# Turning eight second-layer logit units to [token, slot] in a soft mixture-of-experts and attention kernel

## What was changed

In layer 1 the eight units of the second slot half and the last two token groups are made as [token, slot]: one unit is a token tile against the 512 slots of the half. Their dispatch steps (n = 24 to 31) need no transposes; the high and low parts are made from the exponentials themselves. The maximum and the sum over tokens now lie across partitions: an elementwise running maximum and a running sum over the eight tiles (VectorE), each turned by four transposes and reduced, and the shift of the exponential is spread to a row by four more transposes, copied by ScalarE, and added to each of the eight units by VectorE. The maximum of the second half moves from the end of the logits to dispatch step 4, its sums from step 27 to step 29.

```diff
+def turned_unit(layer, sc, g):
+    return layer == 1 and sc >= HC and g >= OWN_G
+
+def turned_step(layer, n):
+    return layer == 1 and n >= NT + OWN_G * GT
...
-        if u in half_end:
+        if u in half_end and (layer, half_end.index(u)) != (1, 1):
             steps.append(("slot_max", layer, half_end.index(u)))
...
+        if layer == 1 and n == 4:
+            steps += [("far_turn", layer), ("slot_max", layer, 1)]
+        if layer == 1 and n == 6:
+            steps.append(("far_spread", layer))
+        if layer == 1 and 9 <= n < 9 + 2 * GT:
+            steps.append(("far_shift", layer, n - 9))
+        if layer == 1 and NT + 6 <= n < NT + 5 + 2 * GT:
+            steps.append(("far_add", layer, n - NT - 5))
+        if layer == 1 and n == ND - 3:
+            steps.append(("far_total", layer))
-        if n in (NT - 5, ND - 5):
+        if n in (NT - 5, ND - (5 if layer == 0 else 3)):
             steps.append(("slot_sums", layer, n // NT))
...
 # VectorE
         def token_max_of(f, u):
             sc, g = ORDER[f][u]
             dve.wait_ge(logit_out, f * UNITS + u + 1)
+            if turned_unit(f, sc, g):
+                d = (g - OWN_G) * GT + sc - HC
+                if d >= 2:
+                    dve.wait_ge(far_step, d - 1)
+                if d:
+                    first = lt[:, OWN_G, HC, :] if d == 1 else far_acc[:, :]
+                    dve.tensor_tensor(far_acc[:, :], first, lt[:, g, sc, :], ALU.max).then_inc(far_step, 1)
+                return
             dve.tensor_reduce(gmax[:, sc, g:g + 1], lt[:, g, sc, :], AX_X, ALU.max).then_inc(token_max, 1)
...
         def slot_max(f, h):
             half = slice(h * HC, (h + 1) * HC)
-            dve.wait_ge(token_max, f * UNITS + HALF_AT[f][h])
+            groups = slice(0, NG)
+            if (f, h) == (1, 1):
+                groups = slice(0, OWN_G + 1)
+                dve.wait_ge(far_turned, 1)
+                dve.tensor_reduce(far_top[:, :], tr_banks[1][:, :].rearrange("p (c t) -> p c t", t=P), AX_X, ALU.max).then_inc(far_step, 1)
+                dve.wait_ge(far_step, FAR_TOP)
+                dve.tensor_tensor(gmax[:, half, OWN_G], far_top[:, :], slot_shift[:, half], ALU.add).then_inc(far_step, 1)
+                dve.wait_ge(far_step, FAR_TOP + 1)
+                dve.wait_ge(token_max, 2 * UNITS - 2 * GT)
+            else:
+                dve.wait_ge(token_max, f * UNITS + HALF_AT[f][h])
             if f:
                 dve.wait_ge(exp_done, f * NSC * NG)
-            dve.tensor_reduce(neg_max[:, half], gmax[:, half, :], AX_X, ALU.max, negate=True).then_inc(half_max, 1)
+            dve.tensor_reduce(neg_max[:, half], gmax[:, half, groups], AX_X, ALU.max, negate=True).then_inc(half_max, 1)
+            if (f, h) == (1, 1):
+                dve.wait_ge(half_max, half_count(1, 1))
+                dve.tensor_tensor(far_neg[:, :], neg_max[:, half], slot_shift[:, half], ALU.add).then_inc(far_step, 1)
+
+        def far_shift(f, d):
+            g, c = OWN_G + d // GT, HC + d % GT
+            dve.wait_ge(far_rows_out, 1)
+            dve.tensor_tensor(lt[:, g, c, :], lt[:, g, c, :], far_rows[:, :], ALU.add).then_inc(far_step, 1)
+
+        def far_add(f, d):
+            e = lambda d: et[(d // GT) % 2][:, d % GT, :]
+            dve.wait_ge(exp_done, 2 * UNITS - 2 * GT + d + 1)
+            if d >= 2:
+                dve.wait_ge(far_step, FAR_SHIFTED + d - 1)
+            dve.tensor_tensor(far_acc[:, :], e(0) if d == 1 else far_acc[:, :], e(d), ALU.add).then_inc(far_step, 1)
+
+        def far_total(f):
+            dve.wait_ge(far_turned, 3)
+            dve.tensor_reduce(gsum[:, HC:NSC, OWN_G], v_banks[0][:, :].rearrange("p (c t) -> p c t", t=P), AX_X, ALU.add).then_inc(far_step, 1)
 
         def exp_transpose(f, n):
...
-            dve.tensor_tensor(ep_lo[n % 2][:, :], v_banks[n % 2][:, :], rd(ep_hi[n % 2][:, :]), ALU.subtract).then_inc(e_lo_done, 1)
+            e = et[n // GT % 2][:, n % GT, :] if turned_step(f, n) else v_banks[n % 2][:, :]
+            dve.tensor_tensor(ep_lo[n % 2][:, :], e, rd(ep_hi[n % 2][:, :]), ALU.subtract).then_inc(e_lo_done, 1)
...
 # ScalarE
+            if turned_unit(f, sc, g):
+                act.activation(lt[:, g, sc, :], logit_bank(f, u)[:, :], ACT.Copy).then_inc(logit_out, 1)
+                return
             act.activation(lt[:, g, sc, :], logit_bank(f, u)[:, :], ACT.Identity, bias=slot_shift[:, sc:sc + 1]).then_inc(logit_out, 1)
...
+            if turned_unit(f, sc, g):
+                act.wait_ge(far_step, FAR_NEG + (g - OWN_G) * GT + c + 1)
+                act.activation(et[q % 2][:, c, :], lt[:, g, sc, :], ACT.Exp).then_inc(exp_done, 1)
+                return
             act.activation(et[q % 2][:, c, :], lt[:, g, sc, :], ACT.Exp, bias=neg_max[:, sc:sc + 1],
                            accum_out=gsum[:, sc, g:g + 1]).then_inc(exp_done, 1)
...
-            act.activation(ep_hi[n % 2][:, :], v_banks[n % 2][:, :], ACT.Copy).then_inc(e_hi_done, 1)
+            act.activation(ep_hi[n % 2][:, :], e, ACT.Copy).then_inc(e_hi_done, 1)
...
 # TensorE
+                if turned_unit(f, sc, g):
+                    tile = slice((sc - HC) * P, (sc - HC + 1) * P)
+                    mm = three(logit_bank(f, u)[:, :], xT_hi[:, g, k, tile], xT_lo[:, g, k, tile], emb_hi[:, k, HALF:SL], emb_lo[:, k, HALF:SL],
+                               k == 0, k == KD - 1)
+                    continue
...
         def exp_transpose(f, n):
+            if turned_step(f, n):
+                return
...
+        def far_turn(f):
+            pe.wait_ge(far_step, 2 * GT - 1)
+            pe.wait_ge(xT_lo_done, 2 * KD * NG)
+            for c in range(HC):
+                mm = pe.transpose(tr_banks[1][:, c * P:(c + 1) * P], far_acc[:, c * P:(c + 1) * P], ident[:, :])
+            mm.then_inc(far_turned, 1)
+
+        def far_spread(f):
+            pe.wait_ge(far_step, FAR_NEG)
+            pe.wait_ge(logit_out, 2 * UNITS)
+            for c in range(HC):
+                mm = pe.transpose(g_banks[1][:, c * P:(c + 1) * P], far_neg[:, c:c + 1].to_broadcast([P, P]), ident[:, :])
+            mm.then_inc(far_turned, 1)
+
+        def far_total(f):
+            pe.wait_ge(far_step, FAR_ADDED)
+            pe.wait_ge(e_lo_done, ND + NT + OWN_G * GT)
+            for c in range(HC):
+                mm = pe.transpose(v_banks[0][:, c * P:(c + 1) * P], far_acc[:, c * P:(c + 1) * P], ident[:, :])
+            mm.then_inc(far_turned, 1)
```

More of the change, by code:

```diff
@@ L86, in maxima_after @@
     return range(taken(u - 1), taken(u))
+FAR_TOP = 2 * GT
+FAR_NEG = FAR_TOP + 2
+FAR_SHIFTED = FAR_NEG + 2 * GT
+FAR_ADDED = FAR_SHIFTED + 2 * GT - 1
+def turned_unit(layer, sc, g):
+    return layer == 1 and sc >= HC and g >= OWN_G
+def turned_step(layer, n):
+    return layer == 1 and n >= NT + OWN_G * GT
 def logits_part(layer, begin, end):
@@ L327, in macaron_kernel @@
     neg_mean = sb("neg_mean", [P, GT // 2])
+    far_top, far_neg = sb("far_top", [P, HC]), sb("far_neg", [P, HC])
     half_inv = neg_row
@@ L361, in macaron_kernel @@
     max_rows = sb("max_rows", [P, T], AT_BC)
+    far_acc, far_rows = sb("far_acc", [P, HALF], AT_BC + 4 * KB), sb("far_rows", [P, HALF], AT_BC + 6 * KB)
     gu_at = [AT_RING, AT_RING + 8 * KB, AT_RING2, AT_EMB, AT_XN, AT_EP]
@@ L437, in macaron_kernel @@
         "o_gated o_hi_done o_lo_done y_mm y_done")
+    far_step, far_turned, far_rows_out = sem_set("far_step far_turned far_rows_out")
     res_loaded = [sem(f"res_loaded{g}") for g in range(NG)]
@@ L883, in slot_sums @@
             dve.wait_ge(exp_done, NSC * NG * f + HC * NG * (h + 1))
-            dve.tensor_reduce(tsum[:, half], gsum[:, half, :], AX_X, ALU.add).then_inc(tsum_done, 1)
+            groups = slice(0, NG)
+            if (f, h) == (1, 1):
+                groups = slice(0, OWN_G + 1)
+                dve.wait_ge(far_step, FAR_ADDED + 1)
+            dve.tensor_reduce(tsum[:, half], gsum[:, half, groups], AX_X, ALU.add).then_inc(tsum_done, 1)
             dve.wait_ge(tsum_done, 2 * f + h + 1)
@@ L1014, in _ @@
               "token_parts": token_parts, "token_max": token_max_of, "over_slots": over_slots,
-              "slot_max": slot_max, "exp_transpose": exp_transpose, "slot_sums": slot_sums, "row_max": row_max_of,
+              "far_shift": far_shift, "far_add": far_add, "far_total": far_total, "slot_max": slot_max, "exp_transpose": exp_transpose, "slot_sums": slot_sums, "row_max": row_max_of,
               "scale_slots": scale_slots, "gelu": gelu, "down": down, "shift": shift_logits,
@@ L1121, in exp_transpose @@
             i = f * ND + n
-            act.wait_ge(e_tr, i + 1)
+            e = v_banks[n % 2][:, :]
+            if turned_step(f, n):
+                e = et[n // GT % 2][:, n % GT, :]
+                act.wait_ge(exp_done, UNITS + n + 1)
+            else:
+                act.wait_ge(e_tr, i + 1)
             if i == 0:
@@ L1133, in spread_rows @@
```

(18 more changed lines are left out.)

## The program it belongs to

```python
def _L0_ffn_ref(x, norm_g, norm_b, slot_g, slot_b, scale, slot_embeds, Wg, bg, Wu, bu, Wd, bd):
    B, N, D = (4, 1024, 256)
    E, S, F = (16, 64, 512)
    ...
    x = _layernorm(x, norm_g, norm_b)
    se = _layernorm(slot_embeds, slot_g, slot_b) * scale
    logits = jnp.einsum('bnd,esd->bnes', x, se)
    dispatch = jax.nn.softmax(logits, axis=1)
    combine = jax.nn.softmax(logits.reshape(x.shape[0], x.shape[1], -1), axis=-1)
    slots = jnp.einsum('bnd,bnes->besd', x, dispatch)
    gate = jax.nn.gelu(jnp.einsum('besd,edf->besf', slots, Wg) + bg[None, :, None, :], approximate=False)
    up = jnp.einsum('besd,edf->besf', slots, Wu) + bu[None, :, None, :]
    eout = jnp.einsum('besf,efo->beso', gate * up, Wd) + bd[None, :, None, :]
    eout = eout.reshape(eout.shape[0], -1, eout.shape[-1])
    return jnp.einsum('bns,bso->bno', combine, eout)

x = L0_attn_x     # (4, 2048, 256)
x = x + 0.5 * _L0_ffn_ref(_layernorm(x), ...)
x = x + _L0_attn_ref(_layernorm(x), ...)
x = x + 0.5 * _L0_ffn_ref(_layernorm(x), ...)
```

## Baseline

| | before |
|---|---|
| time, median (lowest to highest) | 487.28 us (487.18 to 506.48) |
| time of the profiled execution | 487.66 us |
| span of its slowest core | 485.9 us |
| TensorE (PE) matmuls, busy | 472.0 us, 97% |
| VectorE (DVE), busy | 304.2 us, 63% |
| ScalarE (ACT), busy | 282.7 us, 58% |
| GpSimd (POOL), busy | 145.0 us, 30% |
| TensorE's share of the chain that ended last | 88% |
| transposes of exponentials, both layers | 256 |

### One profiled run, no edit

The page is one execution under the profiler, slowest core; times in us unless marked ns, Lnnn a source line. Parts: engine busy times, 40 slices in busy tenths (PEclk is TensorE's granted clock), DMA queues, the critical chain, the costliest instruction groups (busy, mean ns, idle before and its releaser), DMA issues.

```text
span 485.9 us, 7734 instructions; the slowest of 8 cores (484.0 to 485.9 us)
## 1 busy us (share of the span) xinstructions
PE 472.0 (97%) x2863; PEld 364.2 (75%) x2863; DVE 304.2 (63%) x571; ACT 282.7 (58%) x495; POOL 145.0 (30%) x192
## 2 busy tenths in 40 slices
PE   4999999999999999999999999999999999999996
PEld 3877888876666457999888988888788666554696
DVE  3989898753566284796447768766773345644243
ACT  3777685676676343961453545458667868635260
POOL 4214927863333000175002200010475433310000
PEclk9799999999999999999999999999999999999999
DMA  7980408005889995900001100250440378899602
GB/s 195 315 311 0 174 7 254 1 1 175 259 260 267 320 289 186 321 6 1 1 0 45 45 0 1 85 174 1 133 128 1 108 221 250 237 322 298 210 1 87
DMA packets 44153, 69.17 MB, mean 142 GB/s; under 512 B 2236, under 2 KB 26100, under 8 KB 43092
## 3 DMA queue, kind: packets, MB, share of 16 engines
q1 hardware_dynamic: 44096, 68.67, 45.0%
q10 hardware_dynamic: 20, 0.00, 0.0%
HBM read 62.38 MB, written 6.29 MB: 141 GB/s over the span
## 4 chain that ended last, share of the span: by engine, by line
PE 88%; ACT 4%; DVE 3%; DMA 1%; issue 1%; POOL 1%; SPq 0%
PE bank L1251 15%; PE bank L1253 14%; PE bank L1252 14%; PE bank L1418 10%; PE bank L1463 6%; PE bank L1343 5%; PE bank L1482 5%; PE bank L1483 5%; PE bank L1484 5%; PE bank L1447 2%; ACT lt L1167 2%; PE bank L1560 2%; DMA xn<-in_L_attn_x 1%; PE bank L1408 1%; PE bank L1304 1%
## 5 line engine op out<-in xcount | busy, mean ns | idle before, releaser
L693 POOL TENSOR_SCALAR xs_hi<-xn 128x256 fp32r<-128x256 f32 x64 | 40.5, 632 | 115.5 <-PE bank L1253 110.7
L879 DVE TENSOR_TENSOR ep_lo<-bank,ep_hi 128x512 fp32r<-128x512 f32 x64 | 44.0, 688 | 43.2 <-ACT ep_hi L1127 43.1
L1101 ACT ACTIVATE lt<-bank,slot_shift 128x512 f32<-128x512 f32 x64 | 43.9, 689 | 30.5 <-PE bank L1253 30.5
L1418 PE MATMUL bank<-w_gate_up,slots 128*64 128x512 f32 x256 | 58.0, 593 | 0.0
L1251 PE MATMUL bank<-ep_hi,xs_hi 128*128 128x512 f32 x128 | 55.7, 435 | 0.9 <-DVE ep_lo L879 0.3
L1482 PE MATMUL bank<-eo,c_hi 128*128 128x258 f32 x192 | 54.8, 285 | 0.0
L1483 PE MATMUL bank<-eo,c_hi 128*128 128x256 f32 x192 | 54.1, 282 | 0.0
L1484 PE MATMUL bank<-eo,c_lo 128*128 128x258 f32 x192 | 54.0, 281 | 0.0
L1127 ACT ACTIVATE ep_hi<-bank 128x512 fp32r<-128x512 f32 x64 | 38.1, 595 | 24.9 <-PE bank L1343 24.7
L1251 PE MATMUL bank<-xT_hi,emb_hi 128*128 128x512 f32 x128 | 51.5, 402 | 0.7 <-DVE xT_lo L843 0.7
L695 POOL TENSOR_TENSOR xs_lo<-xn,xs_hi 128x256 fp32r<-128x256 f32 x64 | 50.5, 789 | 5.3
(11 more groups left out here) (179 smaller groups left out, 981.3 us busy)
## 6 DMA issues: line engine op xcount, KB each, us to landing
w_gate_up<-in_L_ffn_Wg SPq DMA_DIRECT2D x32, 512.0 KB, 7.4
w_gate_up<-in_L_ffn_Wu SPq DMA_DIRECT2D x32, 512.0 KB, 9.2
w_down<-in_L_ffn_Wd SPq DMA_DIRECT2D x32, 512.0 KB, 10.1
xres<-in_L_attn_x SPq DMA_DIRECT2D x4, 512.0 KB, 11.5
xn<-in_L_attn_x SPq DMA_DIRECT2D x3, 512.0 KB, 9.7
embedding_parts<-emb_hi SPq DMA_DIRECT2D x1, 1024.0 KB, 7.5
embedding_parts<-emb_lo SPq DMA_DIRECT2D x1, 1024.0 KB, 10.1
attention_weight_parts<-new_hi SPq DMA_DIRECT2D x1, 1024.0 KB, 4.4
```

The costliest lines, as they stand in the source:

```text
L879: dve.tensor_tensor(ep_lo[n % 2][:, :], v_banks[n % 2][:, :], rd(ep_hi[n % 2][:, :]), ALU.subtract).then_inc(e_lo_done, 1)
L1101: act.activation(lt[:, g, sc, :], logit_bank(f, u)[:, :], ACT.Identity, bias=slot_shift[:, sc:sc + 1]).then_inc(logit_out, 1)
L1418: mm = pe.matmul(to[j * S:(j + 1) * S, :], slots[:, k, e * S:(e + 1) * S], w_gate_up[GU_PLACE[e]][:, half, k, :], start=False, stop=k == K ...
```

## A guess before measuring

The prediction took TensorE to bound the kernel in layer 1's dispatch. It summed -1.8 + 0.5 + 1.0 = -0.3 us to 487.0 us, no change to speak of, with a range of 485.4 to 488.9 us.

## Measured

The edit cost 0.89% of the run time.

The changed kernel takes 491.75 us (median of four, 491.41 to 492.93) against 487.9 us for the kernel before in the same comparison: 1.0089 times as long, 95% interval 1.0065 to 1.0112. That is 4.3 us more, with 3.2 to 5.5 us inside the interval. It is slower, clear of the noise, and outside the range that was given. The 487.9 us is the median of four executions, one of them slow (506.48 us), and the ratio is taken from the fast executions alone.

The account below looks back on a forecast made before the run.

Parts of the forecast that it names:

- The matmuls saved: TensorE, layer 1's dispatch: eight blocks of transposes leave (-2.9 us), three come in (+1.1 us), net -1.8 us.
- The early cost: Step 4: VectorE gets about 1.3 us of reductions without room for them; 0.5 us returns as TensorE waiting for a low part.
- The eight shift additions of steps 9 to 16: Steps 9 to 16: VectorE's added shift additions meet an emptier VectorE and cost nothing.
- The late cost: Steps 24 to 31: VectorE's added sums and reduction make the low parts of steps 26 and 30 late, 1.0 us given back.
- The load: Steps 24 to 31: low part, sum and two shifts come to 3.2 us on VectorE, while the step shrinks to 1.46 us.
- The idle time: VectorE's idle 4.23 us under the experts' matmuls helps: step 28's parts no longer wait for transposes and can be made there.
- The strongest way to slower: Low parts and sums, reading SBUF alone, slow down together with GpSimd's token parts: 0.3 us more over eight steps, 489.4 us.

## Review

### Why the prediction was wrong

**The main cause.** VectorE's list became the limit of the last eight dispatch steps. Between the experts' matmuls of step 24 and the end of dispatch VectorE is busy 14.80 of 26.36 us in the kernel before and 20.30 of 28.77 us in the kernel after. It works in order, so the low part that TensorE needs stands behind a running sum and two logit shifts, 3.1 us in a step whose matmuls take 1.46. TensorE waits six times, 4.69 us in all. With twelve of VectorE's logit shifts and eight of ScalarE's exponentials moved out of these steps the waits fell to 1.16 us and the stretch to 24.84 us, 1.44 us below the 26.28 us of the kernel without the change and with the same move. Of the 3.53 us of waits that went, 0.52 us was ScalarE's and 3.0 us the length of VectorE's list. These windows of core 1 show it, kernel before, kernel after, kernel after with the shifts moved (window, then busy us and instructions of PE, PEld, DVE, ACT, POOL, then clock, DMA share, GB/s):

```profile
403.26:429.62 26.36, 26.00 (x146) 16.35 (x144) 14.80 (x24) 18.56 (x33) 8.11 (x13) 1.00 0.94 275
```

```profile
405.64:434.41 28.77, 24.09 (x122) 13.92 (x120) 20.30 (x31) 18.41 (x31) 10.32 (x13) 1.00 0.87 265
```

```profile
405.95:430.79 24.84, 23.68 (x122) 13.94 (x120) 11.48 (x19) 14.38 (x23) 9.03 (x13) 1.00 0.91 267
```

**The matmuls saved, -1.8 us.** The prediction credited five blocks of transposes that TensorE no longer has. The count was right: eight blocks leave, three come in, 20 instructions fewer. The credit was lost in the last eight steps: in the changed kernel it is worth nothing there. With four transposes put back on TensorE in each of the eight steps, the stretch took 28.81 us instead of 28.77. TensorE's list sets the end only where the others keep its pace, and in these steps they no longer do. The lost credit and the late waits below are one loss and not two: between the experts' matmuls of step 24 and the end of dispatch TensorE has six blocks fewer (about -2.2 us at 0.36 us each) and 4.34 us more of waits, together 2.2 us of the 2.4 us measured.

**The early cost, 0.5 us.** This was for VectorE's work on the maximum in step 4, and it was right in mechanism and size. The chain of the maximum holds VectorE for 1.5 us, and TensorE waits 0.55 to 0.81 us, by core, for the low part of step 5. The stretch from step 2 to step 24 took 1.1 us more, of which 0.5 us is one block of transposes net. The other 0.6 us is this wait and one of 0.28 us in step 23, less small delays that the changed kernel mostly lacks: five steps of the kernel before took 0.58 to 0.72 us from the transposes to the first matmul, where most take 0.36. One reading was slightly off: the low part and the maximum over slots take 2.0 us in the rows (357.02 - 355.02), not 2.1. The eight shift additions of steps 9 to 16 cost nothing, as forecast; they took 0.68 us at the median.

**The late cost, 1.0 us.** This is the step that failed: the term for VectorE's late low parts was mis-sized, 4.69 us of waits where the kernel before has 0.35, so 4.3 us instead of 1.0. The load was right, low part, sum and two shifts at 3.2 us in a step of 1.46 us (measured 3.1), and so were the two steps named, 26 and 30, whose waits are the longest before a low part, 1.29 and 1.00 us. But the 1.0 us was not worked out from that load: by it one such step already leaves the next low part 1.7 us behind. Its parts:

- Contention, VectorE's operations slowed while GpSimd works, stood in the sum only as the spread of the running sums (0.7 to 0.9 us) and in the 1.71 us of the shifts; for the low parts it was kept for the prediction's way to slower. Before, the low part reads one operand from PSUM and takes 0.69 us every time. In the turned steps both operands lie in SBUF, and it takes 0.84 us at the median and up to 1.10; the running sums take 0.88 and up to 1.21. With GpSimd's operations in these steps cut to 8 columns low parts and sums took 0.68 us, and the stretch 26.54 us instead of 28.77. So 2.2 of the 2.4 us that the stretch lost hang on GpSimd's work beside VectorE's: it slows the logit shifts too, as it did before, and each slowed operation lengthens the list ahead of the next low part. Without it 2.40 us of waits remain, enough to eat what the six blocks save, so the change would not have gained even then. The Trainium skill states the rule (SBUF — State Buffer, "Who interferes with whom"): a VectorE instruction with at most one SBUF input does not contend with GpSimd, outside two-port modes that this operation does not have, and one with two contends with a GpSimd instruction that reads SBUF. By that rule the 56 low parts that read PSUM should stay near 0.69 us (677 to 693 ns) and the eight that read SBUF should not (679 to 1101 ns); the traces agree.
- The idle time was credited wrongly. The prediction let VectorE make step 28's low part and sum in the 4.2 us under the experts' matmuls, as these no longer wait for transposes. They wait for ScalarE's copy, and that stands in ScalarE's own list behind eight combine exponentials, 4.25 us. VectorE still sat idle for 3.04 us there. With the parts of steps 25 and 28 put ahead of these exponentials two waits, 0.43 and 0.52 us, were gone, though the kernel as a whole took 492.65 us, no less, as the wait of step 26 grew. The row of before names ScalarE's copy as what ended the idle time, and what held the copy was not asked.
- Only two late low parts were counted, of steps 26 and 30. There were six waits, in steps 25, 26, 28, 29 and 30, and one of them for the gelu product, 0.99 us, which stands in VectorE's list behind the same shifts. Cutting the running sums to 8 columns removed 1.02 us from the stretch and left four of the six waits as they were, so the sums alone do not explain the loss; they come on top of shifts, reduction and slowed low parts.

**The strongest way to slower, 489.4 us.** It named the right mechanism, low parts and sums slowed together with GpSimd, at 0.3 us a step or 2.4 us in all, near the 2.2 us that GpSimd's work was found to cost. Taken in for the likeliest case it would have turned the sign, to +2.1 us, and still have been half of the 4.3 us measured.

**What stays open.** The 1.1 us up to step 24 and the 2.4 us behind it are 3.5 of the 4.3 us. The rest lies ahead of the dispatch, within the difference between cores, and is not put down to anything. Nor are 0.73 of the 1.16 us of waits that stay with the shifts moved: what ScalarE's copy, VectorE's low part and two buffers cost by themselves was not measured alone.

### What to carry to other kernels

Before crediting an engine with removed work, compare what every other engine has per step with the new, shorter step, in the order of its list: 3.1 us of VectorE's operations cannot keep a step of 1.46 us, however idle VectorE is on average (63% busy over the span). Moving an operand from PSUM to SBUF changes what the operation costs beside GpSimd, so take its duration from rows with the same kind of operands and the same neighbours: the logit shifts, two in 1.8 us beside GpSimd and in 1.3 us alone, had shown it in the kernel before. And where an idle stretch is to be used, read which instruction ended it and what stood ahead of that one on its own engine.

### What the runs showed of the hardware

A wait of TensorE can cost more than its own length. With ScalarE's and VectorE's parts of two steps put ahead of ScalarE's exponentials, one wait of TensorE grew from 1.29 to 2.44 us. On seven of eight cores the granted clock was then 0.50 of full speed, the 1.2 GHz level, for some 3 us (416 to 418 us on core 1), and the stretch took 29.3 to 29.6 us; on the one core that kept 1.00 it took 27.98 us, with a wait of 2.46 us, the same as the 2.44 us of core 1. So 1.3 to 1.6 us hung on the clock. In the changed kernel itself, with waits of up to 1.87 us, the granted clock stays at 1.00 in this stretch on all eight cores. Nor does the same wait always have the same end: in the two kernels with the shifts moved TensorE waits 2.02 us behind the dispatch on every core, and the clock then fell to 0.50 for some 3 us on four of the sixteen.

A small operation is not cheap beside a busy neighbour: with the running sums cut to 8 columns they took 154 to 691 ns on VectorE, and with GpSimd's token parts cut to 8 columns their low part on core 1 took 0.20 us twice, beside operations of VectorE that read one operand from PSUM, and 0.52 us six times, beside operations that read both from SBUF.
